# Attention in a fused transformer layer: three groups of small f32 products become pairs of bf16 products

## The chip, the cores and the metric

The kernel runs on the 8 cores of one Trainium2 chip. Every core does the whole layer for two of the sixteen sequences and exchanges nothing with the others. The metric is the device time of the slowest core in microseconds. Engines are named as in the profile: PE multiplies matrices (PEld is its weight load), DVE works on vectors, ACT copies and computes exponentials, POOL (GpSimd) adds, SP starts most transfers.

## What is computed

The input is 16 x 2048 x 1024 in f32. With `LN` a layer norm over the last axis:

```
x = x + attn(LN(x))
    q, k, v = LN(x) @ Wq.T, @ Wk.T, @ Wv.T      # 4 heads of 256
    p = softmax(causal(q k^T));  a = p v         # per head
    A = (elu(q)+1) mem / ((elu(q)+1) z + 1e-6)
    attn = (g * A + (1 - g) * a) @ Wo.T + bo     # g = sigmoid(betas)
x = x + ffn(LN(x))
    ffn(y) = (y @ W1.T + b1) @ W2.T + b2         # one weight pair per core
```

## The kernel before

There are four stages, one after the other on every core: folding W1 and W2 into one matrix, the projections, attention, and the tail with Wo and the folded matrix. All large products are made of bf16 halves: each f32 operand is split into a high half (its bf16 rounding) and a low half (the rest, in bf16), and three products of halves stand for one f32 product.

**The blocks.** The change touches attention alone. A core has 8 pairs of sequence and head; each has 2048 queries in four blocks of 512, taken from the last to the first, so that a block has 16, 12, 8 or 4 tiles of 128 keys under the causal mask. This makes 32 blocks (`NB`) and 320 tiles (`NG`). The last four tiles of a block are 512, 384, 256 and 128 queries wide (`col0`). `LAST[n]` is the last tile of block n. Scores are kept transposed: keys on the partitions, queries along the row.

**The steps.** There is no planner. Each engine walks through the same written order of steps s = 0, 1, 2, ... (`attn_tensor`, `attn_vector`, `attn_scalar`, `attn_gpsimd`, `attn_sync`), and in each step it does its share of several tiles at fixed distances; semaphores hold the engines together.

- Tile s: PE multiplies q and k (line 1046, six products, with the causal mask of line 1052 on the last four tiles) into one of three banks of PSUM (`pb[g % 3]`). It waits for DVE's maximum of the tile three before.
- Tile s-1: ACT copies the scores to a ring in SBUF (`sring`, line 935); DVE folds them into the running maximum `mxr` (lines 968 and 971). The maximum waits for that copy.
- Tile s-20: DVE subtracts the broadcast maximum (line 997).
- Tile s-21: ACT computes the exponentials, once in bf16 as high half into `pring` (946) and once in f32 (948); POOL adds the latter to the block's sums `psr` (lines 1121 and 1124).
- Tile s-22: DVE makes the low half in `pring` (line 1011).
- Tile s-24: PE multiplies the probabilities with v (line 1083, six products).

**Once per block** there are three round trips:

- Maxima. Three steps after the block's last scores PE transposes `mxr` (line 1026), DVE reduces it to four columns `mcol` (line 1005, bank 6), and a step later (for a 4-tile block many steps later, `BCAST`) PE broadcasts these columns to all partitions by four f32 products with the identity (line 1063). The stationary operand is one column repeated 128 times. The broadcast stands between the scores and the probability product of its step.
- Denominators. In step LAST+24, behind the block's last probability product, PE sums `psr` over the partitions: four f32 products with a column of ones (line 1096).
- Second broadcast. In step LAST+25 ACT copies the two output banks to `mixf` (line 927) ahead of its copy of that step's scores; DVE, behind its maximum, takes the reciprocal of the denominators (978) and multiplies it by the gate (982); PE broadcasts the four columns at the end of the step (line 1105). Then DVE scales the output (991), POOL adds the memory part (1132), ACT and POOL split the result into halves (956, 1140), and SP stores it.

ACT, DVE and POOL take their instructions strictly in the written order. POOL starts no transfer in this stage; all of them are SP's.

Of the kernel before, what the change touches and what calls it, by code (L numbers as in the profile page):

```python
# [9 lines left out]
OP = mybir.AluOpType  # L10
# [16 lines left out]
def _build_nc():  # L27
# [42 lines left out]
    def sb(stack, n, w, dt=F32):  # L70
        return stack.enter_context(nc.sbuf_tensor(n, [128, w], dt))
# [11 lines left out]
    cmb = sb(es, "cmb", 128, BF16)  # L83
    onesf = sb(es, "onesf", 128)
    invd = sb(es, "invd", 128)
    boT = sb(es, "boT", NCH)
    b2T = sb(es, "b2T", NCH)
    beT = sb(es, "beT", NCH)
# [77 lines left out]
    dve_mx = sem("dve_mx")  # L166
    pe_t = sem("pe_t")
    dve_red = sem("dve_red")
    pe_mb = sem("pe_mb")
    dve_sub = sem("dve_sub")  # L170
    act_ph = sem("act_ph")
# [358 lines left out]
    def setup_gpsimd(e):  # L530
        e.memset(small[:, 0:1], EPS).then_inc(pool_ones, 1)
        e.memset(small[:, 1:2], 1e-6).then_inc(pool_ones, 1)
        e.memset(onesf[:], 1.0).then_inc(pool_ones, 1)
        e.memset(invd[:], 1.0 / D).then_inc(pool_ones, 1)
        store_m(e, 0)
        for k in range(24, 32):
            e.wait_ge(dve_wsl, k + 1)
            e.dma_start(out=wo_s[:, :, k - 24, :],
                        in_=wost[:].rearrange("p (a d) -> p a d", a=2)
                        ).then_inc(st_wo, 16)  # L540
        store_m(e, 1)
# [283 lines left out]
    mcol = [sb(e3, f"mcol{i}", 4) for i in range(2)]  # L825
    pring = sb(e3, "pring", PRING * 1024, BF16)
    psr = [sb(e3, f"psr{i}", 512) for i in range(2)]
    dcol = sb(e3, "dcol", 8)
    mixf = [sb(e3, f"mixf{i}", 512) for i in range(4)]
    mixhl = [sb(e3, f"mixhl{i}", 1024, BF16) for i in range(4)]  # L830
    amr = [sb(e3, f"amr{i}", 1024) for i in range(2)]
# [86 lines left out]
    def attn_scalar(e):  # L918
        for s in range(STEPS):
# [17 lines left out]
            if 0 <= g < NG:  # L937
                c0 = col0(g)
                e.wait_ge(dve_sub, g + 1)
                if g == 0:  # L940
                    for i in range(4):
                        e.wait_ge(st_qkv[i], 128 * NBLK)
                        e.wait_ge(st_am[i], 16 * 16)
                if g >= PRING:
                    e.wait_ge(pe_pv, g - PRING + 1)
                e.activation(pl(g, 0, c0), sl(g, c0), AF.Exp  # L946
                             ).then_inc(act_ph, 1)
                e.activation(sl(g, c0), sl(g, c0), AF.Exp).then_inc(act_p, 1)  # L948
            n = block_at(s - 27)
            if n >= 0:  # L950
                for c in range(2):
# [6 lines left out]
    def attn_vector(e):  # L958
        for s in range(STEPS):
# [15 lines left out]
            if n >= 0:  # L975
                h = n // 4 % 4
                e.wait_ge(pe_den, n + 1)
                e.reciprocal(dcol[:, 0:4], pb[6][:, 0:4]).then_inc(dve_rd, 1)
                e.wait_ge(dve_rd, n + 1)
                if n >= 1:  # L980
                    e.wait_ge(pe_rb, n)
                e.tensor_scalar(dcol[:, 4:8], dcol[:, 0:4],
                                gt[:, H + h:H + h + 1], None, op0=OP.mult
                                ).then_inc(dve_rc, 1)
            n = block_at(s - 26)
            if n >= 0:
                e.wait_ge(pe_rb, n + 1)
# [13 lines left out]
            if n >= 0:  # L1001
                e.wait_ge(pe_t, n + 1)
                if n >= 2:
                    e.wait_ge(pe_mb, n - 1)
                e.reduce_max(mcol[n % 2][:], pb[6][:].rearrange(
                    "p (a k) -> p a k", a=4), axis=AX.X).then_inc(dve_red, 1)
            g = s - LL
            if 0 <= g < NG:
                c0 = col0(g)
# [4 lines left out]
    def attn_tensor(e):  # L1014
        for s in range(STEPS):
# [39 lines left out]
            if s in BCAST:  # L1055
                n = BCAST.index(s)
                if n == 0:
                    e.wait_ge(dve_lo, 24 * NBLK)
                e.wait_ge(dve_red, n + 1)
                if n >= 2:  # L1060
                    e.wait_ge(dve_sub, LAST[n - 2] + 1)
                for a in range(4):
                    inst = e.matmul(  # L1063
                        pb[(3, 7)[n % 2]][:, a * 128:a * 128 + 128],
                        mcol[n % 2][:, a:a + 1].broadcast_to([128, 128]),
                        idnf[:], start=True, stop=True)
                inst.then_inc(pe_mb, 1)
            g = s - LV
            if 0 <= g < NG:
# [18 lines left out]
                if g == LAST[n]:  # L1088
# [2 lines left out]
                    e.wait_ge(dve_red, m + 1)  # L1091
                    if n >= 1:
                        e.wait_ge(dve_div, 2 * n)
                    e.wait_ge(pool_sum, g + 1)
                    for a in range(4):
                        inst = e.matmul(  # L1096
                            pb[6][:, a:a + 1],
                            psr[n % 2][:, a * 128:a * 128 + 128],
                            onesf[:, 0:1], start=True, stop=True)
                    inst.then_inc(pe_den, 1)  # L1100
            n = block_at(s - 25)
            if n >= 0:
                e.wait_ge(dve_rc, n + 1)
                for a in range(4):
                    inst = e.matmul(  # L1105
                        pb[6][:, a * 128:a * 128 + 128],
                        dcol[:, 4 + a:5 + a].broadcast_to([128, 128]),
                        idnf[:], start=True, stop=True)
                inst.then_inc(pe_rb, 1)

    def attn_gpsimd(e):
        for s in range(STEPS):
            g = s - LU
            if 0 <= g < NG:
# [7 lines left out]
                else:  # L1122
                    e.wait_ge(pool_sum, g)
                    e.tensor_tensor(ps[:, c0:512], ps[:, c0:512], sl(g, c0),  # L1124
                                    op=OP.add).then_inc(pool_sum, 1)
            n = block_at(s - 26)
            if n >= 0:
                e.wait_ge(ld_am[n % 2], 16 * (n // 2 + 1))
# [356 lines left out]
```

## Time and profile before

| | us |
|---|---|
| three timed runs | 3035.23, 3454.31, 3604.91 (median 3454.31) |
| profiled execution, its own time | 3049.88 |
| its span, slowest core (6) | 3048.3 |
| spans of the eight cores | 3021.1 to 3048.3 |
| busy in the span: PE, DVE, ACT, POOL | 2993.2, 1748.6, 1025.2, 966.6 |
| attention stage | about 1510 to 2355 |

The profile is one execution on the slowest core. A row of a timeline gives the start and the length in us, the engine, the line of the kernel, the operation, what it writes and reads, and how often it stands there in a row; in brackets is how long the engine had been idle before it and what ended that. The end of a product is modelled: the next product starts some 0.16 us before the recorded end of the one in front, so the distance of two starts is what a group takes of PE's time. An f32 product is recorded as two, so a group of four shows as x8. Idle time of an engine costs nothing unless another one waits for it.

### The profile page before, as it was taken

The page shows a single profiled execution, that of the slowest core. Times are in us where ns is not written, and L with a number is a line of the kernel's source. Part 1 is how long each engine was busy: PE and PEld are TensorE (multiplying, and loading weights), DVE is VectorE, ACT ScalarE, POOL GpSimd, SP SyncE. Part 2 cuts the span into 40 slices and gives each one's busy share as a digit, 9 for nine tenths or more (in the row PEclk, how much of TensorE's full clock was granted, in tenths as well). Part 3 has the DMA queues.
Part 4 walks back from the last instruction along what each step waited for, and adds up shares of the span by engine and source line. Part 5 has one row for each costly group of instructions (what it writes and reads, how often), then busy time and mean ns, then how long its engine had stood idle before and what let it go on. Part 6 is the DMA issues. An engine that isn't in the chain of part 4 may idle for free.

```text
span 3048.3 us, 45116 instructions; the slowest of 8 cores (3021.1 to 3048.3 us)
## 1 busy us (share of the span) xinstructions
PE 2993.2 (98%) x14704; PEld 1454.3 (48%) x14704; DVE 1748.6 (57%) x2540; ACT 1025.2 (34%) x1861; POOL 966.6 (32%) x992
## 2 busy tenths in 40 slices
PE   8989999999999999999999999999998999999998
PEld 3444444444444444444455555555554444444443
DVE  5556664636364645535288888888887343323332
ACT  3334431222222221212166666666664111101110
POOL 0000022121212121121146667656767332223221
PEclk8899999999999999999999999999999999999999
DMA  7777833132323232212442333223324322222101
GB/s 209 200 222 198 239 110 113 65 109 70 107 69 108 71 109 80 90 59 67 155 141 70 108 101 133 76 90 119 117 93 127 99 83 77 77 80 76 52 18 49
DMA packets 102646, 322.91 MB, mean 106 GB/s; under 512 B 14864, under 2 KB 16144, under 8 KB 96016
## 3 DMA queue, kind: packets, MB, share of 16 engines
q1 hardware_dynamic: 73360, 227.73, 24.4%
q0 software_dynamic: 29056, 92.30, 8.9%
q8 instruction: 121, 1.98, 0.3%
q14 instruction: 109, 0.89, 0.1%
HBM read 210.93 MB, written 109.05 MB: 105 GB/s over the span
## 4 chain that ended last, share of the span: by engine, by line
PE 95%; DVE 1%; issue 1%; POOL 1%; DMA 0%; ACT 0%; SPq 0%; DVEq 0%; ACTq 0%; POOLq 0%
PE pb L765 33%; PE pb L1046 11%; PE pb L515 11%; PE pb L1083 11%; PE pb L1317 11%; PE pb L1337 11%; PE pb L736 3%; PE pb L1063 1%; PE pb L1105 1%; PE pb L743 1%; PE pb L1096 1%; POOL ssac L1390 1%; DVE pring L1011 1%; DMA w1f<-w 0%; PE pb L1026 0%
## 5 line engine op out<-in xcount | busy, mean ns | idle before, releaser
L765 PE MATMUL pb<-ln,ra 128*128 128x512 bf16 x2560 | 644.4, 380 | 0.0
L1124 POOL TENSOR_TENSOR psr<-psr,sring 128x512 f32<-128x512 f32 (+3 forms) x288 | 351.4, 1220 | 206.5 <-ACT sring L948 196.2
L682 DVE TENSOR_TENSOR qst<-pb,qst 128x512 bf16<-128x512 f32 x192 | 132.7, 691 | 484.9 <-ACT qst L632 336.7
L765 PEld LDWEIGHTS pb<-ln,ra 128*128 128x128 bf16 x2560 | 251.2, 98 | 310.9 <-issue 21.0
L515 PE MATMUL pb<-w2hl,w1hl 128*128 128x512 bf16 x1536 | 359.6, 401 | 21.1 <-DVE w2hl L437 20.4
L632 ACT CAST qst<-pb 128x512 bf16<-128x512 f32 x192 | 112.6, 586 | 687.6 <-PE pb L765 687.6
L765 PE MATMUL pb<-rb,ln 128*128 128x512 bf16 x1536 | 332.8, 379 | 0.0
L1011 DVE TENSOR_TENSOR pring<-sring,pring 128x512 bf16<-128x512 f32 (+1 forms) x320 | 319.9, 1000 | 0.0
L798 POOL DMA_DIRECT2D qk_s<-qst x128 | 88.1, 688 | 654.9 <-DVE qst L682 654.9
L1337 PE MATMUL pb<-ln,rb 128*128 128x512 bf16 x1344 | 293.5, 379 | 0.0
L515 PEld LDWEIGHTS pb<-w2hl,w1hl 128*128 128x128 bf16 x1536 | 156.2, 102 | 223.6 <-issue 103.7
L765 PEld LDWEIGHTS pb<-rb,ln 128*128 128x128 bf16 x1536 | 150.3, 98 | 181.2
L971 DVE TENSOR_TENSOR mxr<-pb,mxr 128x512 f32<-128x512 f32 (+3 forms) x288 | 171.5, 595 | 103.9 <-ACT sring L935 102.9
L935 ACT COPY sring<-pb 128x512 f32<-128x512 f32 (+1 forms) x320 | 166.8, 521 | 177.9 <-PE pb L1046 81.6
L1083 PE MATMUL pb<-pring,rb 128*128 128x512 bf16 (+2 forms) x960 | 204.7, 351 | 5.8 <-DVE pring L1011 4.9
L1337 PEld LDWEIGHTS pb<-ln,rb 128*128 128x128 bf16 x1344 | 131.5, 98 | 163.3 <-issue 8.0
L946 ACT ACTIVATE pring<-sring 128x512 bf16<-128x512 f32 (+1 forms) x320 | 182.2, 569 | 76.7 <-DVE sring L997 69.1
L1083 PE MATMUL pb<-pring,ra 128*128 128x512 bf16 (+2 forms) x960 | 204.8, 350 | 0.5 <-DVE pring L1011 0.5
L1046 PE MATMUL pb<-rb 128*128 128x512 bf16 (+2 forms) x960 | 205.1, 350 | 0.0
L1046 PE MATMUL pb<-ra 128*128 128x512 bf16 (+2 forms) x960 | 201.1, 349 | 0.2 <-DVE mxr L971 0.2
L765 PE MATMUL pb<-ln,rb 128*128 128x512 bf16 x512 | 194.0, 379 | 0.0
L997 DVE TENSOR_TENSOR sring<-sring,pb 128x512 f32<-128x512 f32 (+1 forms) x320 | 190.2, 594 | 0.0
(120 smaller groups left out, 3710.4 us busy)
## 6 DMA issues: line engine op xcount, KB each, us to landing
w1f<-w SPq DMA_DIRECT2D x64, 512.0 KB, 4.0
qk_s<-qst POOLq DMA_DIRECT2D x128, 256.0 KB, 2.5
w2f<-w2t SPq DMA_DIRECT2D x64, 256.0 KB, 4.4
xnat<-x SPq DMA_DIRECT2D x32, 512.0 KB, 4.3
xT<-xt SPq DMA_DIRECT2D x64, 256.0 KB, 8.1
am_s<-amb POOLq DMA_DIRECT2D x64, 256.0 KB, 4.0
v_s<-qst POOLq DMA_DIRECT2D x128, 128.0 KB, 2.4
ra<-qk_s SPq DMA_DIRECT2D x16, 1024.0 KB, 12.0
```

The lines of the kernel that those rows point to most:

```text
L515: inst = e.matmul(pb[it][:], a_, b_, start=(c == 0 and p == 0), stop=(c == NI - 1 and p == 2))
L765: inst = e.matmul(pb[T % 4][:], st_, mv_, start=(c == 0 and p == 0), stop=(c == NCH - 1 and p == 2))
L935: e.copy(sl(g, c0), pb[g % 3][:, c0:512]).then_inc(act_s, 1)
L946: e.activation(pl(g, 0, c0), sl(g, c0), AF.Exp).then_inc(act_ph, 1)
L971: e.tensor_tensor(mx[:, c0:512], pb[g % 3][:, c0:512], mx[:, c0:512], op=OP.max).then_inc(dve_mx, 1)
L997: e.tensor_tensor(sl(g, c0), sl(g, c0), pb[(3, 7)[n % 2]][:, c0:512], op=OP.subtract).then_inc(dve_sub, 1)
L1011: e.tensor_tensor(pl(g, 1, c0), sl(g, c0), pl(g, 0, c0), op=OP.subtract).then_inc(dve_pl, 1)
L1046: inst = e.matmul(pb[g % 3][:, c0:512], reg[:, ko:ko + 128], reg[:, qo + c0:qo + 512], start=(c == 0 and p == 0), stop=(c == 1 and p == 2 ...
L1083: inst = e.matmul(pb[4 + c][:, c0:512], reg[:, vo:vo + 128], pl(g, p % 2, c0), start=(i == 0 and p == 0), stop=(g == LAST[n] and p == 2))
L1124: e.tensor_tensor(ps[:, c0:512], ps[:, c0:512], sl(g, c0), op=OP.add).then_inc(pool_sum, 1)
L1317: inst = e.matmul(bank[:], ra[:, so:so + 128], reg[:, mo:mo + 512], start=(c == 0 and p == 0), stop=(c == NCH - 1 and p == 2))
L1337: inst = e.matmul(bank[:], rb[:, so:so + 128], ln_tile(n, p % 2, c), start=(c == 0 and p == 0), stop=(c == NCH - 1 and p == 2))
```

## The change

The three groups of f32 products become bf16 products on high and low halves: eight in place of four, in pairs that add up in PSUM. The moving operands (the identity, the ones) are exact in bf16. To have the halves:

- `mcol` (maxima): DVE copies the four columns to bf16 and subtracts, two operations and two waits more behind its reduction, ahead of the low halves of its step.
- `dcol` (reciprocals times gate): the product is written in bf16 at once, and a second DVE operation makes the rest, behind one more wait.
- `psr` (sums, 128 x 512): ACT copies them to bf16 in step LAST+22, behind its exponentials, once POOL's last sum is done; POOL subtracts in step LAST+23, behind its sum. Both are two-buffered in `pshl`.

PE now waits for the low halves: `dve_ml`, `pool_sl`, and, under its old name, `dve_rc`.

```
@@ attn_scalar, behind the exponentials of the step @@
+            n = block_at(s - LU - 1)
+            if n >= 0:
+                e.wait_ge(pool_sum, LAST[n] + 1)
+                if n >= 2:
+                    e.wait_ge(pe_den, n - 1)
+                e.copy(pshl[n % 2][:, 0:512], psr[n % 2][:]
+                       ).then_inc(act_sh, 1)
@@ attn_vector, reciprocals @@
-                e.reciprocal(dcol[:, 0:4], pb[6][:, 0:4]).then_inc(dve_rd, 1)
+                e.reciprocal(dcol[:], pb[6][:, 0:4]).then_inc(dve_rd, 1)
                 e.wait_ge(dve_rd, n + 1)
                 if n >= 1:
                     e.wait_ge(pe_rb, n)
-                e.tensor_scalar(dcol[:, 4:8], dcol[:, 0:4],
+                e.tensor_scalar(dhl[:, 0:4], dcol[:],
                                 gt[:, H + h:H + h + 1], None, op0=OP.mult
-                                ).then_inc(dve_rc, 1)
+                                ).then_inc(dve_rh, 1)
+                e.wait_ge(dve_rh, n + 1)
+                e.scalar_tensor_tensor(dhl[:, 4:8], dcol[:],
+                                       gt[:, H + h:H + h + 1], dhl[:, 0:4],
+                                       op0=OP.mult, op1=OP.subtract
+                                       ).then_inc(dve_rc, 1)
@@ attn_vector, behind the reduction of the maxima @@
+                e.wait_ge(dve_red, n + 1)
+                e.tensor_copy(mhl[n % 2][:, 0:4], mcol[n % 2][:]
+                              ).then_inc(dve_mh, 1)
+                e.wait_ge(dve_mh, n + 1)
+                e.tensor_tensor(mhl[n % 2][:, 4:8], mcol[n % 2][:],
+                                mhl[n % 2][:, 0:4], op=OP.subtract
+                                ).then_inc(dve_ml, 1)
@@ attn_tensor, maxima (the second broadcast likewise, with dhl) @@
-                e.wait_ge(dve_red, n + 1)
+                e.wait_ge(dve_ml, n + 1)
                 if n >= 2:
                     e.wait_ge(dve_sub, LAST[n - 2] + 1)
                 for a in range(4):
-                    inst = e.matmul(
-                        pb[(3, 7)[n % 2]][:, a * 128:a * 128 + 128],
-                        mcol[n % 2][:, a:a + 1].broadcast_to([128, 128]),
-                        idnf[:], start=True, stop=True)
+                    for p in range(2):
+                        o = 4 * p + a
+                        inst = e.matmul(
+                            pb[(3, 7)[n % 2]][:, a * 128:a * 128 + 128],
+                            mhl[n % 2][:, o:o + 1].broadcast_to([128, 128]),
+                            idnb[:], start=(p == 0), stop=(p == 1))
@@ attn_tensor, denominators @@
-                    e.wait_ge(pool_sum, g + 1)
+                    if n == 0:
+                        e.wait_ge(pool_ones, 5)
+                    e.wait_ge(pool_sl, n + 1)
                     for a in range(4):
-                        inst = e.matmul(
-                            pb[6][:, a:a + 1],
-                            psr[n % 2][:, a * 128:a * 128 + 128],
-                            onesf[:, 0:1], start=True, stop=True)
+                        for p in range(2):
+                            o = 512 * p + a * 128
+                            inst = e.matmul(
+                                pb[6][:, a:a + 1],
+                                pshl[n % 2][:, o:o + 128], onesb[:, 0:1],
+                                start=(p == 0), stop=(p == 1))
@@ attn_gpsimd, behind the sum of the step @@
+            n = block_at(s - LU - 2)
+            if n >= 0:
+                e.wait_ge(act_sh, n + 1)
+                e.tensor_tensor(pshl[n % 2][:, 512:1024], psr[n % 2][:],
+                                pshl[n % 2][:, 0:512], op=OP.subtract
+                                ).then_inc(pool_sl, 1)
```

## Rows read from the trace of the kernel before

**Rows 1.** Cores: span of the slowest core and mean granted clock.

```profile
core 6: 3048.3 us, clock 0.984
```

**Rows 2.** Page, chain that ended last: shares of the span by engine.

```profile
PE 95%; DVE 1%; issue 1%; POOL 1%; DMA 0%; ACT 0%; SPq 0%; DVEq 0%; ACTq 0%; POOLq 0%
```

**Rows 3.** Stretch table: length; busy PE, PEld, DVE, ACT, POOL; granted clock, DMA, GB/s.

```profile
1510.00:2355.00 845.00, 833.28 (x4879) 472.98 (x4878) 708.98 (x1121) 531.48 (x1089) 545.33 (x450) 0.99 0.32 106
```

**Rows 4.** PE's waits by line: us in total, times, longest.

```profile
PE pb L1083 <- DVE pring L1011: 5.4, 7, 1.4
```

**Rows 5.** Timeline of PE: block ends in one period, and the stage's end.

```profile
1784.24 1.11 PE L1063 MATMUL pb<-idnf,mcol 128*128 128x128 f32 x8
1785.19 0.50 PE L1083 MATMUL pb<-pring,ra 128*128 128x128 bf16 x6
1785.52 1.00 PE L1096 MATMUL pb<-onesf,psr 128*128 128x1 f32 x8
...
1788.98 1.05 PE L1105 MATMUL pb<-idnf,dcol 128*128 128x128 f32 x8
...
1818.84 1.00 PE L1096 MATMUL pb<-onesf,psr 128*128 128x1 f32 x8
...
1822.35 1.05 PE L1105 MATMUL pb<-idnf,dcol 128*128 128x128 f32 x8
...
1837.80 1.05 PE L1063 MATMUL pb<-idnf,mcol 128*128 128x128 f32 x8
...
1842.48 1.05 PE L1105 MATMUL pb<-idnf,dcol 128*128 128x128 f32 x8
...
1849.22 1.00 PE L1096 MATMUL pb<-onesf,psr 128*128 128x1 f32 x8
...
1853.03 1.13 PE L1105 MATMUL pb<-idnf,dcol 128*128 128x128 f32 x8
...
1869.64 1.13 PE L1063 MATMUL pb<-idnf,mcol 128*128 128x128 f32 x8
...
2339.52 1.29 PE L1096 MATMUL pb<-onesf,psr 128*128 128x1 f32 x8 [1.38 <-POOL psr L1124]
```

**Rows 6.** Timeline of DVE: reductions and scalar products of the same blocks.

```profile
1783.16 0.69 DVE L1005 TENSOR_REDUCE mcol<-pb 128x4 f32<-128x512 f32 x1
...
1787.80 0.23 DVE L982 TENSOR_SCALAR dcol<-dcol,gt 128x4 f32<-128x4 f32 x1 [0.18 <-DVE dcol L978]
...
1821.85 0.23 DVE L982 TENSOR_SCALAR dcol<-dcol,gt 128x4 f32<-128x4 f32 x1 [0.18 <-DVE dcol L978]
...
1835.20 0.68 DVE L1005 TENSOR_REDUCE mcol<-pb 128x4 f32<-128x512 f32 x1
...
1842.03 0.23 DVE L982 TENSOR_SCALAR dcol<-dcol,gt 128x4 f32<-128x4 f32 x1 [0.18 <-DVE dcol L978]
...
1852.66 0.23 DVE L982 TENSOR_SCALAR dcol<-dcol,gt 128x4 f32<-128x4 f32 x1 [0.17 <-DVE dcol L978]
...
1868.71 0.68 DVE L1005 TENSOR_REDUCE mcol<-pb 128x4 f32<-128x512 f32 x1
```

**Rows 7.** Timeline of POOL: sums of tile LAST+2, and one beside a reciprocal.

```profile
1783.17 1.26 POOL L1124 TENSOR_TENSOR psr<-psr,sring 128x512 f32<-128x512 f32 x1 [1.62 <-ACT sring L948]
...
1816.49 1.27 POOL L1124 TENSOR_TENSOR psr<-psr,sring 128x512 f32<-128x512 f32 x1 [2.88 <-ACT sring L948]
...
1821.97 1.27 POOL L1124 TENSOR_TENSOR psr<-psr,sring 128x512 f32<-128x512 f32 x1 [1.93 <-ACT sring L948]
...
1847.44 1.27 POOL L1124 TENSOR_TENSOR psr<-psr,sring 128x512 f32<-128x512 f32 x1
```

**Rows 8.** Groups by shape: busy us, mean ns; attention, and projections.

```profile
L1011 DVE TENSOR_TENSOR pring<-sring,pring 128x512 bf16<-128x512 f32 x224 | 255.9, 1142 | 0.0
...
L242 DVE TENSOR_TENSOR ln<-xT,ln 128x512 bf16<-128x512 f32 x64 | 43.7, 684 | 0.0
```

More of the change, by code:

```diff
@@ L85, in _build_nc @@
     invd = sb(es, "invd", 128)
+    onesb = sb(es, "onesb", 2, BF16)
     boT = sb(es, "boT", NCH)
@@ L168, in _build_nc @@
     dve_red = sem("dve_red")
+    dve_mh = sem("dve_mh")
+    dve_ml = sem("dve_ml")
+    dve_rh = sem("dve_rh")
+    act_sh = sem("act_sh")
+    pool_sl = sem("pool_sl")
     pe_mb = sem("pe_mb")
@@ L534, in setup_gpsimd @@
         e.memset(invd[:], 1.0 / D).then_inc(pool_ones, 1)
+        e.memset(onesb[:], 1.0).then_inc(pool_ones, 1)
         store_m(e, 0)
@@ L827, in _build_nc @@
     psr = [sb(e3, f"psr{i}", 512) for i in range(2)]
-    dcol = sb(e3, "dcol", 8)
+    dcol = sb(e3, "dcol", 4)
+    mhl = [sb(e3, f"mhl{i}", 8, BF16) for i in range(2)]
+    dhl = sb(e3, "dhl", 8, BF16)
+    pshl = [sb(e3, f"pshl{i}", 1024, BF16) for i in range(2)]
     mixf = [sb(e3, f"mixf{i}", 512) for i in range(4)]
@@ L1104, in attn_tensor @@
                 for a in range(4):
[L1105 to L1108, printed above, removed]
+                    for p in range(2):
+                        o = 4 * p + a
+                        inst = e.matmul(
+                            pb[6][:, a * 128:a * 128 + 128],
+                            dhl[:, o:o + 1].broadcast_to([128, 128]),
+                            idnb[:], start=(p == 0), stop=(p == 1))
                 inst.then_inc(pe_rb, 1)
```

## The prediction

> **What bounds the kernel now.** I read the cores first: core 6 is the slowest, 3048.3 us, and the page profiles it [rows 1]. Its own time is 3049.88 us, 1.6 us around the span, and the sum below is made against that. Of the three timed runs one (3035.23) lies beside it; the two others lie 14 and 18% above it, and so does their median of 3454.31, which is no measure of this kernel undisturbed. My forecast is for undisturbed executions. The chain that ended last is 95% PE [rows 2], so only what PE does or waits for can move the time. The change touches one stage, attention, 1510 to 2355 us: PE is busy 833.3 of 845 us, DVE 709.0, ACT 531.5, POOL 545.3, at a granted clock of 0.99, which is the 2.4 GHz level [rows 3]. PE's waits there are small; the largest, for DVE's low halves of the probabilities, is 5.4 us in 7 times [rows 4], and by the timeline they lie at the stage's ends. So at first sight PE is the bound, and whatever shortens PE shortens the kernel. The question is how close behind PE the others run, because each of the three edited PE groups takes its input from DVE or POOL moments before it starts. For this I read the timelines of one period of four blocks (16, 12, 8 and 4 tiles; 1786.4 to 1889.6, there are 8 periods).
>
> **What PE sheds.** Per block PE issues three groups of four f32 products, each recorded as eight. The broadcast of maxima starts at 1784.24, the next group at 1785.19: 0.95, of which a row without a late start (1.05 instead of 1.11 long) makes 0.89. The denominators are 1.00 long, the second broadcast 1.05, less the same 0.16 of overlap: 0.84 and 0.89 [rows 5]. Together 2.62 us per block. The change makes each group eight bf16 products of 128 weights. The nearest row is six bf16 products of 128 columns, 1785.19 to 1785.52: 0.055 each [rows 5], so 0.44 a group, 1.32 a block. PE sheds 1.3 us per block, 42 us over 32. The denominators have one moving column, so this may be too high for them; the ends for a group are 0.2 (half the row) and 0.89 (no cheaper than f32). I take 0.44, for the shape is the same in two groups of three.
> The Trainium skill (TensorE: Matmul & The Clock Gate, Weight-path perf modes) has weight loads of 128 non-f32 weights run about twice as fast; by it the denominators would be nearer 0.25, 0.2 less on a group. That adds 0.2 at one block in four and nothing where a wait follows, some 1.6 us in all.
>
> **The maxima: a longer way on DVE.** DVE reduces, and now also copies to bf16, waits, subtracts. Neither small op stands in the trace; the nearest is the 4-column scalar product, 0.23, with 0.18 of waiting for its predecessor on the same engine [rows 6]. I take 0.20 and 0.18 for each: 0.75 more before the broadcast may start (bounds 0.5 and, if POOL shuts it out, 1.8). Is there room? 16-tile block: reduced at 1835.88, used at 1837.80, room 1.9. 12 tiles: 1869.39 to 1869.64, 0.25. 8 tiles: 1783.85 to 1784.24, 0.39 [rows 5, 6]. 4 tiles: ample, as its broadcast is held back to a later step. So the gain of 0.45 stays in the 16- and 4-tile blocks, while the waits of 0.5 and 0.36 leave -0.05 and 0.1 in the others: 0.95 per period in place of 1.8.
>
> **The denominators: a longer way through ACT and POOL.** By the order of steps the sum was done three steps before PE used it. Now ACT copies them a step later and POOL subtracts two steps later, behind the sum of tile LAST+2; with 1.27 for such an op that ends at 1784.43 + 1.27 = 1785.7 against PE's 1785.52 (16 tiles), at 1819.0 against 1818.84 (12), at 1850.0 against 1849.22 (4) [rows 5, 7]. So the start slips by 0.2, 0.2 and 0.75, and the end moves by -0.25, -0.25 and +0.3; in the 8-tile block, where a broadcast stands ahead of the denominators on PE, I see no wait, -0.45. ACT's copy can also hold ACT for POOL's last sum, in front of the eviction of a tile of scores; behind it stand DVE's maxima and PE's next tile, which has three banks of room. I cost that at nothing. ACT has 313 us idle in the stage, and it costs up to 0.6 a block if that room is gone.
>
> **The second broadcast.** DVE's low half of the reciprocals adds a wait and an op behind the scalar product, 0.18 + 0.23 = 0.41. The room is 0.95, 0.27, 0.22 and 0.14 us for 16, 12, 8 and 4 tiles (1788.03 to 1788.98, 1822.08 to 1822.35, 1842.26 to 1842.48, 1852.89 to 1853.03) [rows 5, 6]. It is so small because this reciprocal stands in DVE's order behind the maximum of a tile that ACT evicts only after two copies of the output banks. That path starts at the end of the last probability product, not of the denominators, so a quicker group of denominators only arrives earlier and waits. The start moves by the later of the two: -0.25, +0.14, +0.19, +0.3. With 0.45 shed behind it: -0.7, -0.31, -0.26, -0.15, or -1.4 per period.
> Sum: -0.95 - 1.4 = -2.4 us per period, of the 5.2 that PE sheds. Queued behind a waiting broadcast are PE's probability product or next scores; behind DVE's new ops are its subtraction and low halves.
>
> **POOL against DVE.** The low halves of the probabilities, two SBUF inputs, take 1142 ns on average; the same form in the stage before, where POOL computes nothing, takes 684 [rows 8]. So a DVE op of this kind loses 0.46 to POOL on average. The change adds two or three such DVE ops per block and one POOL op. Placed in the rows: after the 12-tile block's scalar product (to 1822.08) the new op falls inside POOL's op of 1821.97 to 1823.24 [rows 6, 7], about 1 us; in the 4-tile block and at the 12-tile maxima POOL is busy too, 0.6 each. If all of it counts it is +2.2 per period; not at all, 0. The scalar product of the 4-tile block ran at 0.23 [rows 6] while POOL worked, but it has one SBUF tensor. I take half, 1.1.
> The Trainium skill (SBUF — State Buffer, Who interferes with whom) says that a two-input DVE op and a GpSimd op that reads SBUF shut each other out for the whole instruction. By that rule, which the 1142 against 684 supports, the full 2.2 would stand.
> Net -1.3 per period, -9 over seven. In the last, no scores are left to cover anything and the denominators already wait 1.38 for POOL's sum at 2339.52 [rows 5]; a copy (0.6) and a subtraction (1.27) join that path twice, partly filled by PE's other waits there: +3. 3049.9 - 9 + 3 = **3044 us**.
>
> **The rivals.** (a) The forecast, gain swallowed by just-in-time inputs: 0.56, own range 3030 to 3056. (b) PE's full gain arrives, as DVE, ACT and POOL are paced by PE's scores and would all move up: 42 less the last period's 3, 3011 us. For it: PE is 98% busy; against: the room of 0.14 to 0.39 at five of the eight broadcasts of a period. 0.14. (c) The other side: DVE becomes the bound. Place: the stretch from the second broadcast on, where DVE runs without idle. Price: 1.16 us of new ops and waits, three losses of 0.46, and one more on a low half, 3.0 per block against 1.3 shed by PE. DVE now idles 136 us of 845, 4.2 per block; minus 3.0 and minus PE's 1.3 that is nothing. If the idle can't be used, as it lies in the wide steps, about half of the 1.7 difference shows, 0.8 x 32 = +26: 3075 us. It decides once DVE has no wait for ACT's evictions left around the block ends. 0.24. (d) The bf16 groups are no cheaper (a weight load from a repeated column may not speed up): the waits stay, 0.75 - 0.25 and 0.75 - 0.39 at maxima, 0.14, 0.19 and 0.75 behind, plus 1.1, 3.0 per period: 3050 + 24 + 3 = 3077 us. 0.06.
>
> **The numbers.** A measurement of this kernel can tell about 2%, 61 us, from no change. Even (b) lies inside it, and so do (c) and (d). Over 2% faster needs more than PE sheds: 0.02. Over 2% slower needs 1.9 us per block net, all losses at once: 0.04. Within: 0.94. The range holds (a), (c) in most and the nearer part of (b), and leaves out 2 in 10: 3014 to 3074.
>
> **What would show it.** Each of the three groups eight records about 55 ns apart. PE waiting for DVE's low-half column before most second broadcasts and before the maxima of 12- and 8-tile blocks, 0.1 to 1 us each, and for POOL's subtraction before the denominators of 16, 12 and 4 tiles. The new DVE ops near 0.2 in some blocks, 1 in others. The sum of PE's waits in attention rising from about 10 us by 20 to 35, with its busy time down by 40. The forecast is wrong if those waits stay near 10 (b), if PE's low-half waits fill every period (c), or if the groups stay near 0.9 (d).

## The result

The changed kernel is slower: 1.0095 times the time of before, 95% interval 1.0081 to 1.0109. It took 3066.25, 3066.31 and 3072.3 us against 3035.23 and 3040.53 of the kernel before, about 29 us more, counting for both kernels only executions in which no die fell to a lower clock. I had forecast 3044 us, 6 less than before, with a range to 3074. The time lies inside the range, the sign is wrong. Below 2%, it counts as no change, as forecast.

The profiled execution took 3072.3 us. First its slowest core (columns as in rows 1):

```profile
core 2: 3070.4 us, clock 0.985
```

The chain that ended last, by engine, answers to [rows 2]. PE's share fell from 95 to 81%; DVE, ACT, POOL and issue took what PE lost:

```profile
PE 81%; DVE 8%; issue 5%; ACT 2%; POOL 2%; DMA 0%; DVEq 0%; SPq 0%; ACTq 0%; POOLq 0%
```

The attention stage as a stretch table (length; busy PE, PEld, DVE, ACT, POOL; clock), 1510 to 2372 us, answers to [rows 3]:

```profile
1510.00:2372.00 862.00, 777.07 (x4748) 407.83 (x4747) 741.39 (x1197) 536.94 (x1101) 575.27 (x476) 0.97 0.28 98
```

This core came to the stage some 23 us earlier, at 1487 us, so the row leaves out its beginning and cannot be subtracted from the row before; its clock is lower too, 0.97 against 0.99. The whole stage on core 7, at 0.99:

```profile
1487.00:2355.00 868.00, 782.81 (x4866) 414.53 (x4865) 749.50 (x1215) 548.50 (x1119) 578.97 (x478) 0.99 0.29 103
```

Before, core 6 took 840.6 us from PE's first to its last instruction in the stage, 828.9 of them busy, also at 0.99. So PE is 46 us less busy and the stage 27 us longer: PE waits some 73 us more. The distance from the first scores of one pair of sequence and head to the next shows where. The first is 70.1 us in both kernels, since most ends of blocks lie behind it. The six others are 102.1 us before, where the clock held (core 3), and 105.3 to 106.6 after (core 7), mostly 3.3 more and 22 us in all. The other 10 us came in the last period.

PE's waits answer to [rows 4], us in total, times, longest; the first three are the three groups of the change:

```profile
PE pb L1132 <- POOL pshl L1167: 26.5, 17, 6.7
PE pb L1095 <- DVE mhl L1034: 26.4, 22, 2.2
PE pb L1143 <- DVE dhl L1004: 22.3, 23, 1.9
...
PE pb L1056 <- DVE mixf L1014: 3.8, 8, 1.1
```

Before, the same three groups waited 1.4, 0.4 and 1.3 us, and the transposes (last row) 0.9. So 75 us of new waits stand against what PE sheds. That is read from the timelines, from start to start: 0.44 us for a broadcast (before 0.89), 0.20 for the denominators (before 0.87), in all 1.57 per block or 50 us. A wait is counted from the recorded end of the product in front, 0.16 us after the next could have started; for some 60 waits more this adds about 10 us. That makes 35 us, where the kernels differ by 29, and by 28 to 35 between cores with the same granted clock (0.986 to 0.991).

The waits are nearly the same in every period, and differ by the block. Median over the periods, read from the gaps in PE's timeline, beside the forecast's:

| wait in us, in front of | 16 tiles | 12 | 8 | 4 | forecast |
|---|---|---|---|---|---|
| broadcast of maxima | 1.48 | 0.31 | 1.42 | 0 | 0, 0.5, 0.36, 0 |
| denominators | 0 | 0.47 | 0 | 1.55 | 0.2, 0.2, 0, 0.75 |
| second broadcast | 0.03 | 1.25 | 0.75 | 0.92 | 0, 0.4, 0.6, 0 |

(The last row's forecast is the start it gave less PE's own arrival; 1.1 us of losses to POOL came on top.) Together 8.2 us per period, and 1.3 for eight times 0.16, against 6.3 shed: 3.2, beside the 3.3 measured.

**Where one comes from.** Maxima of a 16-tile block. PE (start, length, in brackets its idle time and what ended it):

```profile
1827.29 1.46 PE L1076 MATMUL pb<-rb 128*128 128x512 bf16 x6
1830.22 0.61 PE L1095 MATMUL pb<-idnb,mhl 128*128 128x128 bf16 x8 [1.48 <-DVE mhl L1034]
```

DVE in the same stretch:

```profile
1826.97 0.69 DVE L989 TENSOR_TENSOR mxr<-pb,mxr 128x512 f32<-128x512 f32 x1 [1.73 <-ACT sring L946]
...
1827.91 0.68 DVE L1028 TENSOR_REDUCE mcol<-pb 128x4 f32<-128x512 f32 x1
1828.70 0.17 DVE L1031 CAST mhl<-mcol 128x4 bf16<-128x4 f32 x1
1828.97 1.00 DVE L1034 TENSOR_TENSOR mhl<-mcol,mhl 128x4 bf16<-128x4 f32 x1
```

ACT:

```profile
1825.70 0.62 ACT L965 CAST pshl<-psr 128x512 bf16<-128x512 f32 x1 [1.61 <-POOL psr L1162]
1826.22 0.58 ACT L946 COPY sring<-pb 128x512 f32<-128x512 f32 x1
```

POOL:

```profile
1827.84 1.00 POOL L1162 TENSOR_TENSOR psr<-psr,sring 128x384 f32<-128x384 f32 x1 [1.74 <-ACT sring L959]
1828.80 1.15 POOL L1167 TENSOR_TENSOR pshl<-psr,pshl 128x512 bf16<-128x512 f32 x1
```

ACT waits 1.61 us for POOL's last sum of the 8-tile block of the pair before, until it can make its bf16 copy, and only then evicts the scores (1826.22) that DVE's maximum of 1826.97 needs; the reduction of 1827.91 stands behind that. Then the low half of four columns, 1828.97, takes 1.00 us and ends at 1829.97, as POOL's operation of 1828.80 ends at 1829.95. PE starts at 1830.22. The cast ahead of it (1828.70) started only 0.14 before the end of POOL's operation of 1827.84, and took 0.17.

The groups of DVE's small operations (busy us, mean ns):

```profile
L1034 DVE TENSOR_TENSOR mhl<-mcol,mhl 128x4 bf16<-128x4 f32 x32 | 18.5, 579 | 3.7 <-DVE mhl L1031 0.5
...
L1031 DVE CAST mhl<-mcol 128x4 bf16<-128x4 f32 x32 | 15.1, 473 | 3.3
L1000 DVE TENSOR_SCALAR dhl<-dcol,gt 128x4 bf16<-128x4 f32 x32 | 14.8, 463 | 5.5 <-DVE dcol L996 5.4
L1004 DVE SCALAR_TENSOR_TENSOR dhl<-dcol,gt,dhl 128x4 bf16<-128x4 f32 x32 | 13.7, 427 | 3.7 <-DVE dhl L1000 0.5
```

One that doesn't meet a POOL operation takes 160 to 230 ns, and by the block they do so or take up to 1.3 us. The long ones are the cast in blocks of 12, 8 and 4 tiles (0.67, 0.52, 0.49), the low half of the maxima at 16 and 8 (1.00), that of the reciprocals at 4 (0.95), and the scalar product itself at 12 (1.28), DVE first and POOL beside it:

```profile
1811.82 1.28 DVE L1000 TENSOR_SCALAR dhl<-dcol,gt 128x4 bf16<-128x4 f32 x1 [0.17 <-DVE dcol L996]
```

```profile
1811.82 1.26 POOL L1162 TENSOR_TENSOR psr<-psr,sring 128x512 f32<-128x512 f32 x1 [1.41 <-ACT sring L959]
```

POOL is 6 ns ahead here. In [rows 6] and [rows 7] the same product was 0.12 us ahead of POOL (1821.85 against 1821.97) and took 0.23.

**The denominators of a 4-tile block.** PE:

```profile
1842.71 0.34 PE L1132 MATMUL pb<-onesb,pshl 128*128 128x1 bf16 x8 [1.55 <-POOL pshl L1167]
...
1846.64 0.55 PE L1143 MATMUL pb<-idnb,dhl 128*128 128x128 bf16 x7 [0.92 <-DVE dhl L1004]
```

POOL in the same stretch:

```profile
1840.96 1.60 POOL L1167 TENSOR_TENSOR pshl<-psr,pshl 128x512 bf16<-128x512 f32 x1
1843.75 2.72 POOL L1184 TENSOR_TENSOR mixhl<-mixf,mixhl 128x512 bf16<-128x512 f32 x2
```

DVE:

```profile
1845.54 0.95 DVE L1004 SCALAR_TENSOR_TENSOR dhl<-dcol,gt,dhl 128x4 bf16<-128x4 f32 x1
```

POOL's subtraction (1840.96) ends at 1842.56, then PE's denominators start. It is 1.60 long, not 1.27, and it stands behind the sum of its step (1839.74 to 1841.00). The low half of the reciprocals (1845.54) then takes 0.95 beside POOL's pair of 1843.75.

**The last period.** The denominators of the 12-tile block (4.64 us here) and of the 8-tile block (6.7) answer to the last of [rows 5]:

```profile
2340.93 0.34 PE L1132 MATMUL pb<-onesb,pshl 128*128 128x1 bf16 x8 [4.64 <-POOL pshl L1167]
```

### The profile page after: what moved, and what is told of

The parts are those of the page before. It is cut to its first block, busy times and chain, and to the rows that moved or that the text cites. A ratio compares the mean times of both kernels' runs of the same rounds, so it can differ in the third digit from the quotient of the medians.

```text
span 3070.4 us, 45468 instructions; the slowest of 8 cores (3048.7 to 3070.4 us)
## 1 busy us (share of the span) xinstructions
PE 2942.2 (96%) x14704; PEld 1397.2 (46%) x14704; DVE 1794.4 (58%) x2636; ACT 1043.0 (34%) x1893; POOL 1000.3 (33%) x1025
## 4 chain that ended last, share of the span: by engine, by line
PE 81%; DVE 8%; issue 5%; ACT 2%; POOL 2%; DMA 0%; DVEq 0%; SPq 0%; ACTq 0%; POOLq 0%
PE pb L772 32%; PE pb L1361 11%; PE pb L1381 10%; PE pb L521 10%; PE pb L1076 6%; PE pb L1115 6%; PE pb L743 3%; DVE pring L1041 2%; DVE sring L1020 1%; DVE mxr L989 1%; PE pb L750 1%; ACT sring L946 1%; DVE mixf L1014 1%; POOL ssac L1434 1%; ACT sring L959 0%
## 5 line engine op out<-in xcount | busy, mean ns | idle before, releaser
L521 PE MATMUL pb<-w2hl,w1hl 128*128 128x512 bf16 x1536 | 337.1, 383 | 20.3 <-DVE w2hl L443 19.6
L1041 DVE TENSOR_TENSOR pring<-sring,pring 128x512 bf16<-128x512 f32 (+1 forms) x320 | 313.4, 979 | 3.6 <-ACT sring L959 3.6
```

Of the source, the lines that this page charges most:

```text
L521: inst = e.matmul(pb[it][:], a_, b_, start=(c == 0 and p == 0), stop=(c == NI - 1 and p == 2))
L1041: e.tensor_tensor(pl(g, 1, c0), sl(g, c0), pl(g, 0, c0), op=OP.subtract).then_inc(dve_pl, 1)
```

## The experiments

All ratios are to the kernel before on the same chip. Theory A: what costs is the wait in front of each of PE's groups, through DVE operations that POOL shuts out (one that comes second ends only with POOL's operation), ACT's wait for POOL and POOL's subtraction. Theory B: DVE is the bound, each operation added to it counts.

### The three parts alone, and a cheaper one

Each undoes two of the parts of the diff; the last is the kernel before with

```
-                e.reduce_max(mcol[n % 2][:], pb[6]...
+                e.reduce_max(mhl[n % 2][:, 0:4], pb[6]...     # bf16
+                        mhl[n % 2][:, a:a + 1].broadcast_to([128, 128]),
+                        idnb[:], start=True, stop=True)
```

> The kernel before with the maxima part of the change alone (bf16 pairs in the broadcast of maxima, two more DVE operations). PE sheds 0.44 us per block, 14 us in all. Theory A (what costs is the wait in front of each group, and the long waits are POOL shutting out DVE's small low-half operation): waits of 0.3 us in front of the broadcast of the 12-tile blocks and 1.4 us of the 8-tile blocks stay as in the changed kernel, 1.7 per period, while the 1.5 us of the 16-tile blocks goes, as it is the denominators' copy that holds up ACT there; 14 - 13.5, so within 4 us of the kernel before. Theory B (DVE is the bound, every added operation counts): the 16-tile wait stays and the kernel is about 10 us slower.

Measured: 0.9976 (0.9964 to 0.9989), 7 us faster, a little beyond the 4 expected. PE's waits for the low half of the maxima:

```profile
PE pb L1083 <- DVE mhl L1022: 7.5, 15, 1.0
```

The 16-tile wait is gone, and the 8-tile wait is 0.58, not 1.4: with no subtraction on POOL only the cast meets POOL (0.52), the low half takes 0.16. Theory B fails here: two operations more on DVE per block, and the kernel is faster.

> The kernel before with the denominators part alone (ACT's copy, POOL's subtraction, bf16 pairs against ones). PE sheds 0.67 us per block, 21 us in all. Theory A: it waits 0.5 us at the 12-tile and 1.5 us at the 4-tile blocks of each period, some 11 us in the last period, and the shorter group only makes PE wait for the second broadcast's reciprocals (room 0.27, 0.22 and 0.14 us before), 1.3 us per period; ACT's wait for POOL's last sum shows as a new wait of ACT of about 1.6 us per period in front of a score tile. In sum 10 to 17 us slower, the worst of the three parts. Theory B (DVE is the bound): DVE gets no operation here, so the kernel is not slower and may gain up to 20 us.

Measured: 1.0071 (1.0051 to 1.0090), 21 us slower, a little beyond Theory A's 10 to 17, and against B. (Cores of this kernel and of the one before with the same granted clock differ by 15 to 18 us.) Waits at the denominators, and at the second broadcast, still f32:

```profile
PE pb L1118 <- POOL pshl L1151: 27.8, 27, 5.8
...
PE pb L1127 <- DVE dcol L1000: 8.7, 14, 0.9
```

Here the 16-tile blocks wait too (0.47), and the 4-tile blocks 1.03, not 1.5. The second row is the room of the second broadcast used up, as said: a shorter group in front of a start that doesn't depend on it only waits.

> The kernel before with the second broadcast alone (one more DVE operation, bf16 pairs). PE sheds 0.44 us per block, 14 us. Theory A: the denominators stay long, so PE comes 0.67 us later to the second broadcast than in the changed kernel and waits less: about 0.6, 0.1 and 0.3 us at 12, 8 and 4 tiles in place of 1.25, 0.75 and 0.92; about 5 us faster than before. If the waits are the same whatever stands before (additive), 8 us slower.

Measured: 1.0049 (1.0025 to 1.0073), 15 us slower. The 5 us faster of Theory A missed, and the 8 slower lies at the edge of the interval, which is 8 to 22. The waits are 0.88, 0.09 and 1.73 us at 12, 8 and 4 tiles. The last of them by the timeline of this kernel, DVE first:

```profile
1836.12 0.95 DVE L997 SCALAR_TENSOR_TENSOR dhl<-dcol,gt,dhl 128x4 bf16<-128x4 f32 x1
```

POOL beside it:

```profile
1834.33 2.73 POOL L1158 TENSOR_TENSOR mixhl<-mixf,mixhl 128x512 bf16<-128x512 f32 x2
```

PE, which waits for it:

```profile
1837.22 0.61 PE L1123 MATMUL pb<-idnb,dhl 128*128 128x128 bf16 x8 [1.72 <-DVE dhl L997]
```

The low half is 0.95 us long; POOL's two operations of 1834.33 end at 1837.06, and so does it. I had reasoned from PE's arrival alone and left out that the operation itself is as long as what is left of POOL's. The new waits are 22 us, some 2 more for the hidden 0.16 of each, less the 14 shed: 10. Cores with the same granted clock (0.987 to 0.994) differ by 7 to 12 us between this kernel and the one before. So the waits explain that difference; the rest of the 15 goes with the lower clock that several cores of this kernel were granted (down to 0.981, before not under 0.985).

> The kernel before with one edit: DVE's reduction writes the maxima in bf16 itself and PE broadcasts them with four bf16 products. Maximum and denominator use the same rounded value, so it cancels in the softmax. PE sheds 0.67 us per block, 21 us; DVE gets nothing new. Theory A: no new wait, 15 to 21 us faster. Theory B (DVE is the bound, PE's time is worth nothing): within 5 us of before.

Measured: 0.9932 (0.9915 to 0.9950), 21 us faster, as Theory A has it: where nothing is added, PE's time is the kernel's time. Periods are 99.3 us in place of 102.1, for 4 x 0.67 = 2.7 shed.

The three parts come to -0.24, +0.71 and +0.49, in sum +0.96% against +0.95 measured together. That is in part luck: by periods the parts make -0.1, +1.4 and +0.9 us, 2.2 in place of 3.3. One wait, the 16-tile maxima's, arises only when the denominators' copy and subtraction are there too.

### Is it POOL's lock on DVE?

A lock would mean that a DVE operation which reads two operands from SBUF, or casts within it, can't proceed while POOL's operation runs. If so, an operand in PSUM should undo it.

```
-                e.reciprocal(dcol[:], pb[6][:, 0:4])
+                e.reciprocal(pb[6][:, 8:12], pb[6][:, 0:4])
                 # scalar product and low half read pb[6][:, 8:12]
+                mc = (mcol[n % 2][:] if n % 4 == 3
+                      else pb[(3, 7)[n % 2]][:, 0:4])
-                e.reduce_max(mcol[n % 2][:], ...
+                e.reduce_max(mc, ...
                 # cast and low half read mc
```

> The changed kernel, but the four columns (maxima, reciprocals) are written to PSUM by DVE, so that DVE's small operations read at most one operand from SBUF; same operations, same order, same waits (the 4-tile blocks' maxima stay in SBUF). Theory A (POOL shuts out DVE operations that read two operands from SBUF, or cast within it, for a whole POOL operation): the cast, the subtraction and the low half of the reciprocals last 0.15 to 0.25 us everywhere in place of 0.5 to 1.3; PE's waits fall by 0.8 us at the maxima of 16 tiles, 1.2 of 8 tiles, by 1.0 and 0.7 at the second broadcast of 12 and 4 tiles, 3.7 per period, 28 us in all: about the time of the kernel before. Theory B (it is the number of DVE operations and waits, wherever they read): no change against the changed kernel, 0.9% slower than before.

Measured: 1.0032 (1.0020 to 1.0044). DVE's small operations, busy us and mean ns; `mcol` is the control, the 4-tile blocks' maxima left in SBUF:

```profile
L1000 DVE TENSOR_SCALAR dhl<-pb,gt 128x4 bf16<-128x4 f32 x32 | 7.1, 222 | 5.6 <-DVE pb L996 5.5
L1004 DVE SCALAR_TENSOR_TENSOR dhl<-pb,gt,dhl 128x4 bf16<-128x4 f32 x32 | 7.1, 221 | 3.8 <-DVE dhl L1000 0.7
...
L1033 DVE CAST mhl<-mcol 128x4 bf16<-128x4 f32 x8 | 4.5, 566 | 0.8
L1036 DVE TENSOR_TENSOR mhl<-pb,mhl 128x4 bf16<-128x4 f32 x24 | 3.9, 162 | 2.9 <-DVE mhl L1033 0.5
L1033 DVE CAST mhl<-pb 128x4 bf16<-128x4 f32 x24 | 3.9, 161 | 2.5
```

All through PSUM take 161 to 222 ns, the scalar product at 12 tiles too (0.22, not 1.28); the cast that still reads SBUF takes 566. Same operations, same order, same POOL. PE's waits:

```profile
PE pb L1134 <- POOL pshl L1169: 30.8, 25, 5.6
...
PE pb L1097 <- DVE mhl L1036: 12.2, 21, 1.4
PE pb L1145 <- DVE dhl L1004: 10.1, 23, 1.2
```

The two broadcasts fell from 26.4 and 22.3 to 12.2 and 10.1 us. On this chip the changed kernel itself took 3057.67 and 3058.16 us (next run) and this one 3029 in the median: 29 us less, where 28 was expected, and 27 between cores with the same granted clock. This settles the lock.
The Trainium skill (SBUF — State Buffer, Who interferes with whom) states just this: two SBUF inputs on DVE against a GpSimd operation that reads SBUF, and casts, copies and `tensor_scalar` within SBUF in their two-port mode, contend for one pair of ports, and whoever comes second waits for the other's whole instruction; an operation with one SBUF input outside those modes does not. The 566 against 161 ns agree with it, and so does the scalar product that took 1.28 us behind POOL's start and 0.23 ahead of it.

### ACT's wait

> The changed kernel, but ACT makes its bf16 copy of the sums at the head of step LAST+23 in place of the end of step LAST+22, so that it no longer waits 1.6 us for POOL's last sum of the 8-tile block. Theory A (that wait holds up the eviction of a score tile, behind it DVE's maximum, PE's transposes and the 16-tile block's reduction): the wait of 1.5 us at the maxima of the 16-tile blocks goes, the others stay; 11 us faster than the changed kernel, 0.6% slower than before. If that wait comes from POOL's lock on DVE alone: no change, 0.9% slower.

The edit changed nothing on the chip: between the end of one step and the head of the next ACT has no other instruction in these steps, and its order in the trace is the same, instruction for instruction. It is the changed kernel once more. It took 3057.67 and 3058.16 us against 3018 to 3021 before, 39 us more, where the first chip had 29. Part of the 39 is clock: here the cores of the changed kernel were granted 0.991 to 0.993, those of the kernel before 0.993 to 0.996. At 0.993 they took 3049.8 and 3017.3 us, 32 apart, as on the first chip (28 to 35). Why the changed kernel was granted less here wasn't tested.

> Both edits at once: columns through PSUM and ACT's copy a step later. Theory A: the two causes meet at the 16-tile maxima, so the gains do not quite add up; about 35 us faster than the changed kernel, 0.2% faster than before; what stays is 0.5 and 1.5 us at the denominators of 12 and 4 tiles, some 11 us in the last period, and the plain length of the chain. Theory B (DVE bound by operation count): still slower than before by 0.5% or more.

Likewise the same program as the version through PSUM: 1.0037 (1.0022 to 1.0052) beside 1.0032, which says how well two runs of one kernel agree, and nothing of ACT. The true edit:

```
                 e.copy(sl(g, c0), pb[g % 3][:, c0:512]).then_inc(act_s, 1)
+            n = block_at(s - LU - 2)
+            if n >= 0:
+                e.wait_ge(pool_sum, LAST[n] + 1)
+                ...
+                e.copy(pshl[n % 2][:, 0:512], psr[n % 2][:])
```

> The version with the columns through PSUM, and ACT's copy of the sums now truly later: in step LAST+23 behind the eviction of that step's scores, where POOL's last sum is long done. Theory A (ACT's wait for POOL is what is left of the 16-tile maxima wait): 0.65 us of wait gone at the 16-tile maxima, PE's waits for the denominators the same or a few tenths more, as POOL gets its input later; 3 to 6 us faster than with the earlier copy, so 0.1 to 0.2% slower than before. If the wait at the maxima is only the length of DVE's chain: no change, 0.3% slower than before.

Measured: 1.0017 (1.0007 to 1.0027), 5 us less than 1.0032, within the 3 to 6; the two intervals, from two chips, overlap. The wait at the 16-tile maxima went from 0.65 to 0 in every period. PE's waits:

```profile
PE pb L1134 <- POOL pshl L1169: 41.6, 32, 5.6
...
PE pb L1097 <- DVE mhl L1036: 6.6, 14, 1.0
```

Maxima fell from 12.2 to 6.6, denominators rose from 30.8 to 41.6, and the second broadcast's fell from 10.1 to 2.9. In sum they fell only from 53.1 to 51.1: most of the wait moved from one group to another.

### POOL's subtraction

```
     def attn_gpsimd(e):
         for s in range(STEPS):
+            n = block_at(s - LU - 2)      # subtraction first,
+            ...                           # then the step's sum
```

> The version with the columns through PSUM, and POOL's subtraction moved ahead of the sum of its step instead of behind it. Theory A (the denominators wait because the subtraction stands behind a 1.27 us sum whose input comes late): the waits of 0.6, 0.47 and 1.55 us at 16, 12 and 4 tiles go or fall by 1.3, and the 4.6 and 5.6 us in the last period fall by some 2 to 4 each; part comes back as waits of 0.3 to 0.5 at the second broadcasts, whose chain does not start from the denominators. 10 to 15 us faster than with the later subtraction: at or 0.1% below the time of before. Rival (PE's time in front of the second broadcast is worth nothing): within 3 us of the version without this edit.

Measured: 1.0015 (1.0005 to 1.0026), 5 us less than 1.0032 where 10 to 15 were expected; here too the intervals overlap. PE's waits:

```profile
PE pb L1145 <- DVE dhl L1004: 20.9, 24, 1.6
...
PE pb L1097 <- DVE mhl L1036: 14.7, 22, 1.4
PE pb L1134 <- POOL pshl L1156: 7.1, 3, 3.4
```

The denominators fell from 30.8 to 7.1 as expected, but the second broadcast rose from 10.1 to 20.9, and the maxima and the transposes by 2.5 each. So two thirds of the gain went to the rival: PE's time in front of a start that comes from the output banks is worth little.

> The kernel before with the denominators from the high half of the sums alone: ACT's copy and four bf16 products, no subtraction on POOL and no low half, so the denominators are rounded to bf16. Against the denominators part alone it tells POOL's share from ACT's. PE sheds 0.75 us per block, 24 us. Theory A (the wait for POOL's subtraction costs the denominators part its time): no wait at the denominators, waits of 0.4 to 0.6 at the second broadcasts of 12, 8 and 4 tiles, since their chain is fixed; 5 to 12 us faster than before, where the part with the subtraction is 21 us slower. If ACT's copy is the costly one: still 10 us or more slower than before.

Measured: 1.0006 (0.9996 to 1.0017), no difference. The expected 5 to 12 us of gain didn't come, but without POOL's subtraction and the low half the denominators part costs 0.65% less than with them (3 us of it are the four products fewer per block). ACT's copy, which stays, cannot be what cost 21 us. PE's waits, second broadcast and denominators:

```profile
PE pb L1125 <- DVE dcol L1000: 15.4, 23, 1.7
...
PE pb L1116 <- ACT pshl L965: 3.9, 2, 2.1
```

PE sheds 0.77 x 32 = 25 us and gets 15.4 + 3.9 back in these two rows, against 1.3 + 1.4 before. Waits for ACT's copy of the output banks (4.8, before 0.7), the transposes (2.1, before 0.9) and the hidden 0.16 of each wait make up the rest. The 4-tile second broadcast waits 0.90 us, where 0.4 to 0.6 was expected.

### A version that beats both

Maxima in bf16 from the reduction; reciprocals through PSUM, and their group ahead of the step's maximum on DVE; bf16 pairs in the second broadcast; denominators as before.

```
     def attn_vector(e):
         for s in range(STEPS):
+            n = block_at(s - 25)
+            if n >= 0:
+                ...   # reciprocal, high half, low half
             g = s - 1
```

> A version built on the findings: the reduction writes the maxima in bf16 itself (four bf16 products); the reciprocals go through PSUM and their group of three DVE operations stands ahead of the step's maximum, so it starts from the denominators and not from ACT's late eviction, with bf16 pairs in the second broadcast; the denominators stay in f32. PE sheds 0.67 and 0.44 us per block, 36 us. Theory A: no waits in front of either broadcast but in the last period; 30 to 36 us faster than before, 1.0 to 1.2%. Theory B (DVE, with one more operation per block, is the bound): no better than the bf16 reduction alone, 0.7% faster.

Measured: 0.9911 (0.9896 to 0.9925), 2991 to 2995 us against 3018 to 3021, 27 us faster than before, a little under the 30 to 36, and 65 faster than the changed kernel on that chip. PE's waits in front of the groups, denominators first, second broadcast last (the same on core 6, whose clock was 0.992):

```profile
PE pb L1112 <- POOL psr L1142: 3.9, 2, 2.8
...
PE pb L1079 <- DVE mhl L1021: 2.9, 7, 0.5
PE pb L1123 <- DVE dhl L983: 1.8, 2, 1.2
```

Periods are 98.0 us, 4.1 less than 102.1, of 4.45 shed.

> The version with maxima in bf16 from the reduction and the reciprocals through PSUM and ahead of the step's maximum, now with the denominators as bf16 pairs too, POOL's subtraction standing ahead of the step's sum. Against that version PE sheds 0.67 us more per block, 21 us, and the second broadcast's chain now starts from the denominators, so nothing swallows it. Theory A: waits at the denominators below 0.3 per block, some 5 us in the last period; 5 to 12 us faster than the version with f32 denominators, 1.1 to 1.3% faster than before. Theory B (POOL's 32 more operations of 1.3 us push DVE into waits): slower than the version with f32 denominators, 0.5 to 0.8% faster than before.

Measured: 0.9932 (0.9913 to 0.9952), 20 us faster than before: slower than the version without bf16 denominators, though PE sheds 21 us more. That is Theory B's number, but not its mechanism. PE now waits for DVE's maxima in front of scores:

```profile
PE pb L1069 <- DVE mxr L1005: 10.6, 9, 1.4
```

The version with f32 denominators had 1.6 us of that. The new wait is 1.42 us, once per period, here with PE, DVE and ACT in turn:

```profile
1826.31 1.46 PE L1069 MATMUL pb<-rb 128*128 128x512 bf16 x6 [1.42 <-DVE mxr L1005]
```

```profile
1825.74 0.42 DVE L1005 TENSOR_TENSOR mxr<-pb,mxr 128x256 f32<-128x256 f32 x1 [3.56 <-ACT sring L946]
```

```profile
1824.68 0.62 ACT L974 CAST mixhl<-mixf 128x512 bf16<-128x512 f32 x1 [0.61 <-POOL mixf L1167]
```

DVE has been idle for 3.56 us, so it isn't the bound. It waits for ACT's eviction of the scores, and ACT first waits for POOL's two additions to the output (1821.59 to 1824.53). In the version with f32 denominators the same wait of PE is 0.17. So once PE's groups are short, a late POOL reaches PE through ACT. That its 32 subtractions are what makes it late is argued, not shown. The rest is at the end: the last period takes 151.3 us on the quickest core against 145.6, with 8.3 us of waits at the denominators in place of 3.9.

## Why the prediction was wrong

- **What bounds the kernel**: right. PE's time was the kernel's time, as the bf16 reduction alone showed (21 us shed, 21 gained).
- **What PE sheds**: 1.3 us per block forecast, 1.57 measured. The broadcasts were exact (0.44); the denominators took 0.20, which was my lower end, not 0.44. The Trainium skill's rule of faster non-f32 weight loads (TensorE: Matmul & The Clock Gate, Weight-path perf modes), by which I had put 0.25, goes the way of the row. The error was in the kernel's favour.
- **The maxima's chain**: plain, it is 0.54 us (1828.59 to 1829.13 had the low half taken 0.16), under my 0.75. With POOL in it it is 1.38. The 8-tile wait of 1.42 I had as 0.36; with the cast and the low half free of POOL it was 0.23. I had also read as room what is none: PE starts 0.14 to 0.25 us behind its operand's end even where it waits (1830.22 behind 1829.97), so the 0.25 in front of the 12-tile broadcast of maxima and the 0.14 in front of the 4-tile second broadcast were no room.
- **ACT's copy costed at nothing**: this step failed, by itself about 5 us. ACT did wait for POOL:

```profile
ACT pshl L965 <- POOL psr L1162: 16.9, 10, 3.0
```

  I had named the cover (three banks of scores) and not the other thing behind that eviction, the block's reduction.
- **POOL against DVE, half of 2.2 us per period**: this step failed, and it is the largest. I put 1.1 us per period; taking the shared reads away gave back 29 us, 3.6 per period. I had weighed a rule, a row that bore it out (1142 against 684) and a row that seemed not to (0.23 beside a busy POOL), called it even, and left out the 8- and 16-tile maxima. I also explained the 0.23 wrongly, by its one SBUF tensor. In that 4-tile block POOL's operation had 0.16 us left when the product started (1852.66, to 1852.81). At 12 tiles the product had started ahead of POOL's operation before, and took 1.28 us in the changed kernel, where POOL started just ahead of it. The long operation of that block was this one, not the new low half (0.22) on which I had put the 1 us.
- **The denominators' start**: 0.2, 0.2 and 0.75 forecast, 0, 0.47 and 1.55 measured. At 4 tiles POOL's subtraction was stretched to 1.60, and the sum ahead of it started 1.3 us before PE's turn, not 1.8.
- **The second broadcast**: its plain chain is 0.33 (forecast 0.41); that a shorter group ahead of it is swallowed was right, and two experiments show it. What was missing is the lock again: the waits of 1.25 and 0.92 us at 12 and 4 tiles fell to 0.20 and 0.19 with the operands in PSUM. The 0.75 at 8 tiles stayed.
- **The last period**: +3 forecast. PE waits 19 us in front of the three groups there, 16 more than before, and sheds 6: +10. PE's waits in the whole stage rose by 75 us, where I had named 20 to 35.
- **The rivals**: (c) had the sign and nearly the size (+26), and its mark, low-half waits in every period, did appear, but not the mechanism: with two more DVE operations per block and nothing else new, the kernel was faster. It was to decide once DVE has no wait left for ACT's evictions, and the largest of those waits, in front of the maximum, was still 87 us in the changed kernel (column: us in total):

```profile
DVE mxr L989 <- ACT sring L946: 87.2, 97, 2.3
```

  (b) and (d) fell with the rows of PE's groups. What happened is the forecast's own mechanism, just-in-time inputs, with the POOL term mis-sized by a factor of three and ACT's wait left out. That the time fell inside the range is luck: net per period it was 3.3 us slower, where I had 1.3 faster.

## What to carry to other kernels

Before a matmul group is made cheaper, look at how long its input has lain ready: where that is a few tenths of a microsecond, the group's time can't be gained, and each operation put in front of it is paid in full. A tiny DVE operation isn't cheap beside a busy GpSimd if it reads two operands from SBUF, or casts or scales there, and GpSimd has started first; routing one operand through PSUM, or letting the producer write bf16 itself, took that away. And a half that cancels (a softmax maximum) needs no low half at all.

## What the runs showed of the hardware

- A DVE operation on 128 x 4 takes 0.16 to 0.23 us alone and up to 1.3 us when it meets POOL, in nearly the same blocks of every period; which of the two started first decided it for the scalar product (1.28 against 0.23); with one of its operands in PSUM it took 0.16 to 0.22 on average beside the same POOL.
- Eight bf16 products with one moving column took 0.20 us, 25 ns each, with a new weight tile for every one; with 128 columns 55 ns.
- What stayed open: why cores of the changed kernel were granted less clock than those of the kernel before on one chip (0.991 to 0.993 against 0.993 to 0.996), and on the other not.
